# A bias add shared between VectorE and GpSimd, and an output scaling moved to ScalarE, in a graph kernel of two residual layers

## The edit

In steps 11 to 57 VectorE adds b_ff to the fourth row of zin itself, directly ahead of that step's statistics, and waits for that write; GpSimd adds to the other three. In steps 8 to 56 ScalarE scales all four rows of the output, and VectorE's final is gone, with a bare semaphore increment in its place. The two VectorE operations that split the embedding table run at step LEAD + 24 instead of LEAD + 30.

```diff
     def split(g):
-        return 3 if not relaxed(g + 1) else 2 if g < AFTER + T - B - B // 2 else 1 if g < AFTER + 35 else 0
+        return 4 if not relaxed(g + 1) else 2 if g < AFTER + T - B - B // 2 else 1 if g < AFTER + 35 else 0
...
+    def shared(g):
+        return LEAD + 2 <= g < AFTER
+    def shares(g):
+        return min(max(g - LEAD - 2, 0), AFTER - LEAD - 2)
...
         def load(g):
             q = g % SLOTS
             sp.wait_ge(n_z, g - SLOTS + 1)
+            after(sp, n_zv, shares(g - SLOTS + 1))
...
         def z_add(g):          # GpSimd
             after(pool, n_st, g - 1)
+            if shared(g):
+                nj -= 1
...
         def stats(g):          # VectorE
             np_, nj = size(g)
+            if shared(g):
+                q, last_row = g % SLOTS, slice((ROWS - 1) * D, ROWS * D)
+                dve.wait_ge(n_x[q], 16 * (g // SLOTS + 1))
+                dve.wait_ge(n_st, g - 1)
+                dve.tensor_tensor(zin[:, g % 2, last_row], xin[:, q, last_row], bff_row[:], ALU.add).then_inc(n_zv, 1)
+                dve.wait_ge(n_zv, shares(g + 1))
             dve.wait_ge(n_z, g + 1)
...
-        def final(g):          # VectorE
-            q = g % SLOTS
-            np_, nj = size(g)
-            dve.wait_ge(n_r2, g + 1)
-            after(dve, n_out[q], 16 * (g // SLOTS))
-            for j in range(split(g), nj):
-                last = dve.tensor_scalar(on[0:np_, q, j * D:(j + 1) * D], yn[0:np_, q, j * D:(j + 1) * D],
-                                         r2[0:np_, q, j:j + 1], None, ALU.mult, ALU.add, accum_out=row_sum[0:np_, q, j:j + 1])
-            last.then_inc(n_od, 1)
...
             if inside(g - 1) and not relaxed(g):
                 if relaxed(g - 1):
                     dve.wait_ge(n_od, g - 1)
-                final(g - 1)
+                dve.sem_inc(n_od, 1)
...
-            if g == LEAD + 30:
+            if g == LEAD + 24:
                 table_parts()
```

More of the change, by code:

```diff
@@ L169, in build @@
     yn = sb("yn", [P, SLOTS, ROWS * D])
-    row_sum = sb("row_sum", [P, SLOTS, ROWS])
     junk = sb("junk", [P, ROWS, D])
@@ L301, in build @@
     n_z = sem("node_z_ready")
+    n_zv = sem("node_z_last_row_by_vector")
     n_tp = sem("node_z_transposed")
```

## The program it belongs to

```python
# x [50000, 256]; 12500 edges (src, dst), sorted by dst
def layer0(x, edge_index, W_qkv, b_qkv, W_ff, b_ff):
    qkv = x @ W_qkv.T + b_qkv
    att = einsum('mhd,mhd->mh', Q[receivers], K[senders]) * INV_SQRT_DK
    attention = softmax of att over the edges of one receiver
    out = segment_sum(attention[:, :, None] * V[senders], receivers, num_segments=N)
    return out.reshape(N, H * DV) @ W_ff.T + b_ff
def layer1(node_z, node_feats, senders, receivers, edge_weight, edge_feats, ...):
    W = (edge_feats @ W_dist + b_dist) * cut[:, None]
    msgs = embed_table[node_z][senders] * W
    agg = segment_sum(msgs, receivers, num_segments=N)
    return concatenate([node_feats, agg], axis=1) @ W_comb + b_comb
x = layernorm(x + layer0(x, ...))
x = layernorm(x + layer1(..., x, ...))
```

## Where the time went without the edit

| what | before |
|---|---|
| median of 3 executions | 1068.73 us (1066.28 to 1071.12) |
| profiled execution | 1064.08 us, span 1062.4 us |
| TensorE busy, share of span | 1014.2 us, 95% |
| VectorE, ScalarE, GpSimd busy | 929.6, 839.9, 864.4 us |
| chain that ended last | TensorE 88%, VectorE 5%, ScalarE 3% |
| from 160 to 300 us (edge-block steps): TensorE, VectorE, ScalarE, GpSimd busy | 140.00, 126.33, 103.09, 116.25 us |
| zin<-xin,bff_row on GpSimd, 4 rows | x98, mean 2381 ns |
| on<-yn,r on ScalarE, one row | x225, mean 499 ns |

### One profiled run, no edit

How to read it: one execution, slowest core, us unless ns; L and a number is a source line. 1 busy time by engine, 2 the same in 40 slices (tenths; PEclk the granted TensorE clock), 3 DMA queues, 4 the chain that set the end, 5 groups by cost and what they waited for, 6 DMA issues and landing times.

```text
span 1062.4 us, 26176 instructions
## 1 busy us (share of the span) xinstructions
PE 1014.2 (95%) x7400; PEld 962.1 (91%) x7400; DVE 929.6 (88%) x2648; ACT 839.9 (79%) x2548; POOL 864.4 (81%) x774
## 2 busy tenths in 40 slices
PE   4989999999999999999999899989999999999993
PEld 3879999999999999999988788879999999999993
DVE  6988888888999998989889999769999999999992
ACT  1977777777777777777798999887898888888883
POOL 4688888888888888888699999776888888888884
PEclk9999999999999999999999999999999999999997
DMA  5667778666666666666566667957666666666641
GB/s 166 220 223 245 263 253 284 238 231 223 230 230 237 220 230 228 223 228 231 187 232 220 210 235 258 301 178 195 183 192 195 192 202 196 200 195 201 204 138 43
DMA packets 121385, 227.30 MB, mean 214 GB/s; under 512 B 33697, under 2 KB 61464, under 8 KB 121162
## 3 DMA queue, kind: packets, MB, share of 16 engines
q1 hardware_dynamic: 103994, 189.54, 54.4%
q0 software_dynamic: 17248, 36.08, 10.9%
HBM read 137.84 MB, written 93.59 MB: 218 GB/s over the span
## 4 chain that ended last, share of the span: by engine, by line
PE 88%; DVE 5%; ACT 3%; issue 2%; POOL 1%; DMA 1%; DVEq 0%; ACTq 0%; SPq 0%; POOLq 0%
PE ps L898 11%; PE ps L1026 8%; PE ps L877 7%; PE ps L937 5%; PE ps L938 4%; PE ps L939 4%; PE ps L892 4%; PE ps L893 4%; PE ps L891 4%; PE ps L1065 4%; PE ps L1038 2%; PE ps L1007 2%; PE ps L1037 2%; PE ps L1036 2%; PE ps L1006 2%; PE ps L959 2%
## 5 line engine op out<-in xcount | busy, mean ns | idle before, releaser
L710 POOL TENSOR_TENSOR zin<-xin,bff_row 128x1024 f32<-128x1024 f32 x98 | 233.2, 2381 | 32.2 <-DVE stat L1513 16.0
L1541 DVE SCALAR_TENSOR_TENSOR yn<-ps,r,bc 128x256 f32<-128x256 f32 x391 | 169.0, 473 | 52.1 <-PE ps L893 35.2
L898 PE MATMUL ps<-w_mix,zT 128*128 128x256 f32 x780 | 181.9, 383 | 10.7 <-ACT zT L1153 8.1
L898 PEld LDWEIGHTS ps<-w_mix,zT 128*128 128x128 f32 x780 | 143.9, 191 | 32.0 <-ACT zT L1153 10.9
L1168 ACT ACTIVATE junk<-yn 128x256 f32<-128x256 f32 x391 | 157.7, 416 | 2.2 <-DVE yn L1541 2.2
L1513 DVE BATCH_NORM_STATS2 stat<-zin 128x6 f32<-128x256 f32 x391 | 135.4, 407 | 0.0
L763 POOL DMA_INDIRECT xs<-in_x_dram,idx x98 | 94.2, 961 | 29.6 <-issue 29.6
L751 POOL DMA_INDIRECT ty<-in_node_type_dram,src_i x98 | 96.8, 988 | 26.0 <-issue 25.7
L787 POOL DMA_INDIRECT out_dram<-oe,idx x98 | 98.0, 1000 | 24.1 <-issue 20.3
L891 PE MATMUL ps<-mix_hi,z_hi 128*128 128x256 f32 x392 | 113.9, 291 | 0.0
L757 POOL DMA_INDIRECT xd<-in_x_dram,idx x98 | 94.4, 964 | 23.0 <-issue 22.5
(11 more groups left out here) (227 smaller groups left out, 3561.4 us busy)
## 6 DMA issues: line engine op xcount, KB each, us to landing
xin<-in_x_dram SPq DMA_DIRECT2D x97, 512.0 KB, 3.8
out_dram<-on SPq DMA_DIRECT2D x97, 512.0 KB, 3.3
xd_o<-xdT SPq DMA_DIRECT2D x49, 256.0 KB
v_o<-vT SPq DMA_DIRECT2D x49, 256.0 KB, 2.2
v<-v_o SPq DMA_DIRECT2D x49, 256.0 KB, 2.7
xd<-xd_o SPq DMA_DIRECT2D x49, 256.0 KB, 3.7
abc<-a_o SPq DMA_DIRECT2D x196, 64.0 KB, 2.7
sbc<-same_o SPq DMA_DIRECT2D x49, 128.0 KB, 3.1
```

The source lines that it names most:

```text
L710: pool.tensor_tensor(z, xx, bb, ALU.add).then_inc(n_z, 1)
L898: last = mm(ps[0:np_, half(g, j), (j % 2) * D:(j % 2 + 1) * D], zT[:, g % 2, k, j * P:j * P + np_], w_mix[:, k, :], start=k == 0, stop=k = ...
L1541: last = dve.scalar_tensor_tensor(out=yn[0:np_, q, j * D:(j + 1) * D], in0=ps[0:np_, half(g, j), (j % 2) * D:(j % 2 + 1) * D], scalar=r1[0 ...
```

## Forecast, written ahead of the run

TensorE was taken to bound the edge-block steps, with VectorE's stretch up to the q product tight. Growth of 15 to 20 us, less 2 to 3 us back, was summed to 15 us: 1084 us, range 1075 to 1091.

## Timing with the edit

Change in run time: +2.0%.

The changed kernel takes 1086.99 us (median of 4 executions, 1085.92 to 1088.07); the kernel before, run beside it, takes 1067.51 us. The ratio is 1.0198, with a 95% interval from 1.0177 to 1.022: 19.5 us slower. The profiled execution of the changed kernel spans 1086.4 us.

The account below looks back on a forecast made before the run.

Parts of the forecast that it names:

- The main cause: Between TensorE's last product and the next q product: VectorE's added row lengthens a stretch without slack, 15 to 20 us over 47 steps.
- The cost of the addition in a step: Ahead of the statistics on VectorE: 0.33 us for the row, 0.09 us for its write; each step grows 0.32 to 0.42 us.
- 0.10 us of slack: Between xd_lo's end on VectorE and the q product on TensorE: at most this much of the addition could be hidden.
- What comes back: VectorE's tail in about six steps with softmax masks or the table: the removed 0.47 us scaling counts, 2 to 3 us.
- beside the chain: In the edge-block steps: GpSimd's shorter addition and ScalarE's fourth row do not hold TensorE.
- The strongest case for a faster kernel: GpSimd's addition paces the steps; 0.6 us less shortens each some 0.1 us, about 1063 us; chance of over 0.5% faster 0.06.

## Afterwards

### Why the prediction was right

**The main cause, as forecast.** The change was expected to be slower because VectorE's added row stands between y (the first scale, yn) and xd_lo (the low part of a gathered block), a stretch that TensorE's last product of a step starts and for which TensorE's q product of the next step waits. It is so. From y's start to xd_lo's start that stretch grew from 2.10 to 2.56 us, the usual edge-block step from 9.20 to 9.66 us, and the time by 19.5 us, to 1086.99 us, where 1084 was forecast with a range from 1075 to 1091. With the shared addition alone in the kernel before, the time was 1087.67 us against 1066.29; with that addition alone taken out of the changed kernel, it was 1066.64 us; with the same addition at the end of VectorE's part, and GpSimd's apart from it, it was 1064.17 us.

**The cost of the addition in a step was sized too low.** The forecast took 0.33 us for the row and 0.09 us for the wait for its own write, together 0.42 us, less up to 0.10 us of slack, so 0.32 to 0.42 us in each of 47 steps, 15 to 20 us. Measured: 0.45 us from the addition's start to that of the statistics, of which some 0.34 us are the row and 0.11 us the wait (an addition with no wait behind it let the next operation start after 0.34 us), and 0.46 us in a step. There was no slack: the 0.10 us between xd_lo's end and the q product's start stand in the changed kernel too (0.11 us), so they are the time of the handover. With the addition alone shared, the same stretch of 47 steps took 20.8 us more than before, although only 45 of them hold an addition.

**What comes back was sized too high.** The forecast gave 2 to 3 us back in the steps whose tail on VectorE is overfull. In the trace before, only four of these steps were longer than usual, by 1.55 us in all, so there was hardly more than that to win. In the trace with the addition taken out, those steps and all others together took 1.3 us less than before (432.2 against 433.5 us), and the whole time did not change measurably (ratio 1.0003, 0.9977 to 1.003). The other steps gave nothing: VectorE's idle time in front of y grew from 0.80 to 1.22 us there.

**The time came out closer than the growth.** Both sizes erred the same way: a growth of 15 us was forecast and 19.5 us was measured. The forecast of 1084 us lies only 3 us below the measured time because it started from 1068.73 us, and the kernel before took 1067.51 us beside the changed one; that 1.2 us is luck.

**The first shared addition was missed.** The forecast took every addition at one row's length. The first one ran beside GpSimd's and took 2.63 us, 2.2 us more than the usual 0.42 us. Here that is a small part at most: the second xd_lo started 0.6 us later than in the kernel with the addition taken out. But with the addition at the end of VectorE's part such meetings came in 25 of 47 steps, and the kernel took 1081.37 us against 1066.29 us; with GpSimd's addition moved away from VectorE's and nothing else changed it took 1064.17 us. So the meetings were the whole of that loss.

**GpSimd and ScalarE, as forecast, were beside the chain.** The strongest case for a faster kernel was that GpSimd paces the steps, since its gathers and its addition nearly fill them. It fell: with 0.5 us less work on GpSimd in a step and the addition out of the tight stretch, the usual step is 9.20 us, as with all four rows on GpSimd. What GpSimd gained in the changed kernel became waits for TensorE, 33.8 us in 280. ScalarE's fourth row costs nothing that can be measured, as the kernel that keeps it with the addition taken out shows (1066.64 us against 1066.29 us).

### What to carry to other kernels

Before work goes from a full engine to one with idle time, look at where in the step that idle time is. VectorE idled 0.8 us in each step, but all of it ahead of y; behind y there was a chain without a gap back to TensorE, and there 0.42 us of work cost 0.46 us in every step. The same work in the tail was free, once it did not run at the same time as GpSimd's addition; when it did in 25 steps, the kernel lost 15 us. And a gap of 0.1 us between an operation and the one that it releases need not be slack: compare it with the gap that stays when the release is known to come last.

### What the runs showed of the hardware that had not been expected

An addition on VectorE whose two inputs and output lie in SBUF waits for an addition on GpSimd that runs at the same moment: 0.41 us alone, 0.53 to 2.59 us in the 25 long cases of the kernel with the addition at the end of VectorE's part, and in each of the 25 its end came 0.29 or 0.30 us after GpSimd's. GpSimd's lasted 1.8 to 1.9 us whether they met or not, save those of four rows, at 2.4 us. VectorE's operations that read PSUM (y, xd_lo, q) and the statistics kept their lengths. GpSimd's gathers by themselves did not hold the addition: in the changed kernel 46 of the 47 began while a gather ran, and all 46 took at most 0.42 us, as the one at 402.35 us beside a gather from 402.14 us.

The Trainium skill, "SBUF — State Buffer", section "SBUF: two separate sides", states that VectorE and GpSimd have a pair of ports in common, an "exclusive lock, not a bandwidth split", and that VectorE needs it for an operation with two SBUF inputs, against a GpSimd operation that reads SBUF. The 25 meetings agree with that: VectorE's wait ends with the other's end. It also states that whichever starts first gets the pair. There the traces do not fit, by their recorded starts. Three additions of VectorE began shortly ahead of GpSimd's, and all three ended 0.29 or 0.30 us after it all the same: at 70.74 us against 71.27 us in the changed kernel, at 70.53 against 71.05 us with the shared addition alone, and at 262.49 against 262.73 us with the addition late in the step. In the first two VectorE's usual 0.42 us would have been over before GpSimd's addition began. The measurement decides here. All three began while the gather directly ahead of GpSimd's addition ran, and no other addition of VectorE's in these traces began there; what held them stays open.
